# Long cross attentions: one score product per head pair from three stacked parts, with key rows spread through a DRAM buffer

**Profile.** The page is one execution under the profiler, slowest core; times in us unless marked ns, Lnnn a source line. Parts: engine busy times, 40 slices in busy tenths (PEclk is TensorE's granted clock), DMA queues, the critical chain, the costliest instruction groups (busy, mean ns, idle before and its releaser), DMA issues.

```text
span 2818.5 us, 48076 instructions
## 1 busy us (share of the span) xinstructions
PE 2528.5 (90%) x19822; PEld 1921.7 (68%) x19822; DVE 1601.2 (57%) x3267; ACT 1171.9 (42%) x1943; POOL 296.9 (11%) x266
## 2 busy tenths in 40 slices
PE   6999999898898878769889999978997999999768
PEld 3788888555455457458678888856996777777435
DVE  5655663253352536457577777745665766666332
ACT  3333333123222322333256666633443666666421
POOL 1221121000000000110121211100003111111000
PEclk9999999899999989879989999987998999999769
DMA  3000000201001011022110010011211010000132
GB/s 122 24 24 24 24 24 31 72 11 52 22 30 52 1 45 57 23 83 90 46 48 25 25 49 25 2 61 61 90 46 47 25 48 25 25 25 2 60 128 97
DMA packets 74638, 124.76 MB, mean 44 GB/s; under 512 B 5652, under 2 KB 56118, under 8 KB 74423
## 3 DMA queue, kind: packets, MB, share of 16 engines
q1 hardware_dynamic: 74424, 121.69, 12.5%
HBM read 121.16 MB, written 0.52 MB: 43 GB/s over the span
## 4 chain that ended last, share of the span: by engine, by line
PE 62%; issue 17%; DVE 13%; ACT 4%; DVEq 2%; POOL 1%; DMA 1%; POOLq 0%; SPq 0%; ACTq 0%
PE ps L1369 7%; PE ps L870 7%; PE ps L1346 5%; PE ps L888 4%; PE ps L855 4%; PE ps L813 3%; PE ps L856 3%; PE ps L243 2%; PE ps L1758 2%; PE ps L839 2%; PE ps L251 2%; PE ps L1740 2%; PE ps L366 2%; PE ps L1357 1%; PE ps L830 1%
## 5 line engine op out<-in xcount | busy, mean ns | idle before, releaser
L870 PE MATMUL ps<-consts,w 128*128 128x128 f32 (+1 forms) x1664 | 279.1, 281 | 31.1 <-DVE w L1145 15.8
L1137 DVE TENSOR_REDUCE scratch<-ps 128x1 f32<-128x512 f32 (+1 forms) x512 | 262.2, 568 | 41.7 <-PE ps L856 38.9
L1074 ACT ACTIVATE w<-ps 128x512 f32<-128x512 f32 x256 | 153.0, 597 | 275.9 <-PE ps L870 275.9
L1079 ACT ACTIVATE w<-ps,scratch 128x512 f32<-128x512 f32 (+1 forms) x384 | 256.2, 704 | 25.2 <-DVE scratch L1139 18.8
L1145 DVE COPY w<-ps 128x512 f32<-128x512 f32 (+1 forms) x256 | 125.0, 488 | 229.4 <-PE ps L870 228.9
L366 PE MATMUL ps<-rounded 128*128 128x512 f32 x984 | 237.9, 400 | 16.4 <-DVEq L482 12.6
L870 PEld LDWEIGHTS ps<-consts,w 128*128 128x128 f32 (+1 forms) x1664 | 195.3, 140 | 79.3 <-issue 36.9
L366 PEld LDWEIGHTS ps<-rounded 128*128 128x128 f32 x984 | 187.2, 193 | 60.5 <-DVEq L482 12.7
L1369 PE MATMUL ps<-scratch 128*128 128x256 f32 (+2 forms) x896 | 205.4, 383 | 0.0
L855 PE MATMUL ps<-rounded,hT_rounded 128*128 128x512 f32 (+1 forms) x512 | 202.0, 394 | 2.9 <-POOL rounded L1001 2.4
L813 PE MATMUL ps<-rounded 128*128 128x512 f32 (+1 forms) x768 | 187.7, 383 | 9.7 <-DVE rounded L1116 9.7
(11 more groups left out here) (367 smaller groups left out, 4264.5 us busy)
## 6 DMA issues: line engine op xcount, KB each, us to landing
scratch<-in_ctxT SPq DMA_DIRECT2D x32, 801.0 KB, 5.5
w<-in_w_l SPq DMA_DIRECT2D x16, 1024.0 KB, 7.5
scratch<-in_ctx SPq DMA_DIRECT2D x24, 512.0 KB, 5.5
w<-in_w_l SPq DMA_DIRECT2D x16, 512.0 KB, 4.4
w<-in_w_l SPq DMA_DIRECT2D x27, 256.0 KB, 3.1
scratch<-in_w_l SPq DMA_DIRECT2D x6, 1024.0 KB, 13.3
w<-in_fc_w SPq DMA_DIRECT2D x8, 512.0 KB, 4.6
w<-in_mproj_w SPq DMA_DIRECT2D x4, 1024.0 KB, 7.7
```

The source lines that it names most:

```text
L870: ins = pe.transpose(ps[0:n, 4, i * P:(i + 1) * P], self.p[J % 2][:, kt * P:kt * P + n], ident)
L1074: act.activation(o, i, ACT.Copy).then_inc(self.pT_act, 1)
L1079: act.activation(self.p[J % 2][:, a:z], ps[:, 0:4, :].rearrange("p a b -> p (a b)")[:, a:z], ACT.Exp, bias=self.st[:, J % 2:J % 2 + 1]).th ...
L1137: dve.tensor_reduce(part[:, c:c + 1], bank(c, self.WIDTHS[c]), AX.X, ALU.max)
```

**Old kernel.**

| what | value |
|---|---|
| median of 3 runs | 2818.08 us (2817.22 to 2819.08) |
| the profiled execution's own time | 2820.54 us |
| its span in the profile | 2818.5 us |
| TensorE matmul (PE) busy | 2528.5 us, 90% |
| weight load (PEld) busy | 1921.7 us, 68% |
| VectorE (DVE) busy | 1601.2 us, 57% |
| ScalarE (ACT) busy | 1171.9 us, 42% |
| GpSimd (POOL) busy | 296.9 us, 11% |
| transfers of the kernel's queue, share of the 16 DMA engines | 12.5% |

**Computes.**

```python
# layer 2: q = layernorm(x) [8, 64, 256], k = v = ctx [8, 1601, 256]
Q = _split(q @ Wq.T, N_HEADS)
K = _split(k @ Wq.T, N_HEADS)
V = _split(v @ Wq.T, N_HEADS)
scores = jnp.einsum('bhqd,bhkd->bhqk', Q, K) / jnp.sqrt(jnp.asarray(d_k, Q.dtype))
attn = jax.nn.softmax(scores, axis=-1)
out = jnp.einsum('bhqk,bhkd->bhqd', attn, V)
...
return out @ Wo.T
# layer 3 is the same with Wq, Wk, Wv and the biases bq, bk, bv, bo
```

**Patch.** The scores of a unit become one product over 96 partitions: for one head pair, 32 rows of high keys, 32 of low keys and 32 of high keys again stand against high, high and low queries. A slice of keys comes out of the projection with four head pairs on 128 partitions, so its rows have to change partitions. For that every slice is written to DRAM as a high and a low part (two DMAs), read back as three blocks of 32 partitions (three DMAs), and copied by GpSimd into `stacks`, four copies a slice. The queries take the same way once per half, and are read back per sample and half. In the shared attention ScalarE first copies the slice from PSUM (`kept`), GpSimd rounds it to the high part, and the values are transposed from `kept`, where before they were products of the stacks with a folding matrix. In the biased attention ScalarE writes the high part itself. Slices of the biased attention become 402, 400, 400 and 400 keys wide (512, 512, 512 and 66 before, and still in the shared one). The context is loaded in four pieces a sample in place of two, the values have one buffer in place of two in the shared attention, and the order of the work on GpSimd and SyncE is written out slice by slice.

```diff
             def pe_scores(self, pe, b, j, which):
-                J, m, pair = self.J(b, j), j // 4, j % 4
+
+                J, m = self.J(b, j), j // 4
                 for c in which:
+                    a, w = self.span(c)
                     if J:
                         pe.wait_ge(self.exp_done, 3 * J - 2 + min(c, 2))
...
-                    quad, at = 2 * m + pair // 2, (pair % 2) * 2 * S
-                    keys = self.stacks[:, quad, a:a + w]
-                    pe.matmul(bank(c, w), self.q_all[:, quad, at:at + 2 * S], keys, start=True, stop=False)
-                    pe.matmul(bank(c, w), self.q_low[:, quad, at:at + 2 * S], keys, start=False, stop=True)\
-                        .then_inc(self.s_psum, 1)
+                    if j % 4 == 0:
+                        pe.wait_ge(self.k_stacked, self.K(b, m, self.slice_of(a + w - 1)) + 1)
+                        pe.wait_ge(self.q_blocks, 2 * self.U(b) + m + 1)
+                    pe.matmul(bank(c, w), self.q_all[0:self.ROWS, j, :], self.stacks[0:self.ROWS, j, a:a + w],
+                              start=True, stop=True).then_inc(self.s_psum, 1)
...
+            def sp_stack(self, sp, b, m, c):
+
+                w = self.cuts[c][1]
+                n = self.K(b, m, c)
+                for part, (ready, source) in enumerate(((self.k_hi, own(self.high[n % 2])), (self.k_lo, self.low))):
+                    sp.wait_ge(ready, n + 1)
+                    sp.dma_start(self.k_dram[n % 2, part, :, 0:w], source[:, 0:w]).then_inc(self.k_stored, 16)
+                if n:
+                    sp.wait_ge(self.k_stacked, n)
+                sp.wait_ge(self.k_stored, self.STORED * (n + 1))
+                for block, part in enumerate((0, 1, 0)):
+                    sp.dma_start(self.rows[32 * block:32 * block + 32, :, 0:w],
+                                 self.k_dram[n % 2, part, :, 0:w].rearrange("(i d) c -> d i c", i=4))\
+                        .then_inc(self.k_moved, 16)
...
+            def pool_high(self, pool, b, m, c):
+                if not self.shared:
+                    return
+                w = self.cuts[c][1]
+                n = self.K(b, m, c)
+                pool.wait_ge(self.k_kept, n + 1)
+                if n >= 2:
+                    pool.wait_ge(self.k_stored, self.STORED * (n - 1))
+                pool.tensor_copy(self.high[n % 2][:, 0:w], self.kept[n % 2][:, 0:w]).then_inc(self.k_hi, 1)
+
+            def pool_stack(self, pool, b, m, c):
+                a, w = self.cuts[c]
+                n = self.K(b, m, c)
+                pool.wait_ge(self.k_moved, self.MOVED * (n + 1))
+                for i in range(4):
+                    ins = pool.tensor_copy(self.stacks[0:self.ROWS, 4 * m + i, a:a + w],
+                                           self.rows[0:self.ROWS, i, 0:w])
+                ins.then_inc(self.k_stacked, 1)
...
             def pool(self, pool, s):
...
+                last = (0, 1, 0)
                 for b in range(B):
-                    if b:
-                        self.pool_x(pool, b)
-                    for m in range(K2):
-                        self.pool_q(pool, b, m)
+                    for j in range(self.nj):
+                        k = self.slots(b, j)[0]
+                        if last[0] < B:
+                            self.pool_stack(pool, *last)
+                        if j == 0 and b:
+                            self.pool_q(pool, b, 1)
+                        if j == 4 and b + 1 < B:
+                            self.pool_q(pool, b + 1, 0)
+                        if k[0] < B:
+                            self.pool_high(pool, *k)
+                        if j < 4 and b + 1 < B:
+                            self.pool_x(pool, b + 1, j)
+                        last = k
...
             def act_k(self, act, b, m, c, at):
-                a, w = self.span(c, "k")
-                act.wait_ge(self.k_psum, 8 * self.U(b) + 4 * m + c + 1)
-                for half in range(2):
-                    rows_ = slice(64 * half, 64 * half + 64)
-                    o, i = self.stacks[rows_, 2 * m + half, a:a + w], ps[rows_, at, 0:w]
-                    if self.biased:
-                        ins = act.activation(o, i, ACT.Identity, bias=cols[rows_, self.bk(m)])
-                    else:
-                        ins = act.activation(o, i, ACT.Copy)
-                ins.then_inc(self.k_hi, 1)
+                a, w = self.cuts[c]
+                n = self.K(b, m, c)
+                act.wait_ge(self.k_psum, n + 1)
+                if self.shared:
+                    if n >= 2:
+                        act.wait_ge(self.v_psum, n - 1)
+                    act.activation(self.kept[n % 2][:, 0:w], bank(at, w), ACT.Copy).then_inc(self.k_kept, 1)
+                    return
+                if n:
+                    act.wait_ge(self.k_stored, self.STORED * n)
+                act.activation(self.high[n % 2][:, 0:w], bank(at, w), ACT.Identity, bias=cols[:, self.bk(m)])\
+                    .then_inc(self.k_hi, 1)
...
             def dve_k(self, dve, b, m, c, at):
-                a, w = self.span(c, "k")
-                dve.wait_ge(self.k_hi, 8 * self.U(b) + 4 * m + c + 1)
...
+                w = self.cuts[c][1]
+                n = self.K(b, m, c)
+                dve.wait_ge(self.k_hi, n + 1)
+                if n:
+                    dve.wait_ge(self.k_stored, self.STORED * n)
+                high, o = own(self.high[n % 2])[:, 0:w], self.low[:, 0:w]
...
```

More of the change, by code:

```diff
@@ new lines, in __init__ @@
+                    XSEM["queries"] = nc.dram_tensor("cross_queries", (2, P, K2, N), F32)
+                self.k_dram, self.q_dram = XSEM["keys"].ap(), XSEM["queries"].ap()
+                (self.prepared, self.q_psum, self.q_ready, self.q_moved, self.q_blocks, ctx_even, ctx_odd, self.x_hi,
+                 self.x_lo, self.k_psum, self.k_kept, self.k_hi, self.k_lo, self.k_stored, self.k_moved, self.k_stacked, self.v_psum,
+                 self.v_kept, self.pv_psum, self.pv_copied, self.rows_psum, self.rows_taken, self.oT_final,
+                 self.y_ps) = (XSEM[n] for n in names)
@@ L755, in __init__ @@
+                self.loaded = (ctx_even, ctx_odd)
                 self.s_psum, self.max_ready, self.exp_done, self.pT_psum, self.pT_act, self.pT_dve = UNIT
                 W = self.WIDE
+                widths = (CHUNK, CHUNK, CHUNK, W - 3 * CHUNK) if shared else (402, 400, 400, 400)
+                self.cuts = [(sum(widths[:c]), w) for c, w in enumerate(widths)]
+                wide = widths[0]
                 self.VG = HG * self.VH + (HD - 1 if shared else 0)
                 self.VW = 2 * self.VG
-                nw = K2 if shared else 2 * K2
+                nw, nv = (1, 1) if shared else (2, 2)
@@ L761, in __init__ @@
                 ends = []
[L762 to L769, removed]
@@ L770, in __init__ @@
-                self.xT = {"hi": xhi, "lo": xlo}
+                xlo, xhi, self.stacks, qhi, qlo, whi, *high = carve(
+                    (K2, W), (K2, W), (H // 2, W), (K2, N), (K2, N), (nw * K2, D), *([] if shared else [(wide,)]),
+                    memory=cross_rounded, ends=ends)
+                assert ends[0] <= CROSS_ROUNDED
+                *self.v, self.st, self.rden, self.q_rows, self.more = carve(
+                    *[(KT * self.VW + HD,)] * nv, (64,), (2 * S,), (4, S), ((5 if shared else 0) * CHUNK,),
+                    start=ends[0])
@@ L778, in __init__ @@
                                        for g in range(K2)])
-                flat = "p a b -> p (a b)"
-                self.p = [w1[i].rearrange(flat)[:, 0:KEYS] for i in range(2)]
-                self.pT = [w2[i].rearrange(flat)[:, 0:KT * P].rearrange("p (t r) -> p t r", t=KT) for i in range(2)]
                 self.oT = hn[:, :, :].rearrange("p t d -> p (t d)").rearrange("p (k n) -> p k n", k=K2)
                 spare = x0[:, :, :].rearrange("p t d -> p (t d)")
-                self.acc = spare[:, 0:8 * S]
-                self.rden = spare[:, 8 * S:10 * S]
+                self.acc, spare = spare[:, 0:8 * S], spare[:, 8 * S:16 * S]
+                turned = 2 * KEYS
+                parts = turned + 2 * KT * P
+                self.p = [w_all[:, i * KEYS:(i + 1) * KEYS] for i in range(2)]
+                self.pT = [w_all[:, turned + i * KT * P:turned + (i + 1) * KT * P]
+                           .rearrange("p (t r) -> p t r", t=KT) for i in range(2)]
+                piece = lambda memory, i, at=0, n=1: memory[:, at + i * wide:at + (i + n) * wide]
+                if shared:
+                    self.high, self.low = [piece(w_all_rounded, i, parts) for i in range(2)], piece(w_all, 2, parts)
+                    self.kept, rows_ = [spare, piece(self.more, 4)], piece(self.more, 0, 0, 4)
+                else:
+                    self.high, self.low, rows_ = high * 2, piece(spare, 0), piece(w_all, 0, parts, 4)
+                self.rows = rows_.rearrange("p (i c) -> p i c", i=4)
             def U(self, b):
@@ L823, in pe_v @@
```

(166 more changed lines are left out.)

174 lines of the change are left out of this document (78 added, 96 removed).

**Forecast.** TensorE was taken to set the pace in both long cross attentions before; after, a serial ring through DRAM bounds the shared one. 2818 + 256 - 55 + 55 gives about 3075 us, range 2940 to 3200.

**Effect.** Change in run time: +10.1%.

With the change the kernel takes 3103.47 us (3099.98 to 3106.14, 4 runs) against 2818.58 us (2817.22 to 2819.91, 4 runs): 1.101 times the time before, 95% interval 1.0992 to 1.1027. It is 285 us slower; the spans of the two profiled executions differ by 282.0 us (3100.5 and 2818.5). The forecast was 3075 us, slower.

The account below looks back on a forecast made before the run.

Parts of the forecast that it names:

- a serial ring: Shared attention: GpSimd copies slice n before rounding slice n+1, so rounding, low part, store, reads and copies follow serially.
- One turn for a slice of 512 keys: Shared attention: rounding 0.68, low part 0.69, store 3.0, reads 4.2, copies 2.7, semaphores 0.4, together 11.7 us.
- from the low store to the reads: Shared attention: storing a slice to DRAM takes 3.0 us, since 256 KB land in 3.0 us.
- three reads: Shared attention: reading a slice back from DRAM in three transfers takes about 4.2 us.
- four copies: Shared attention: GpSimd's four copies of a slice into the stacks take 2.7 us.
- The slice of 66 keys: Shared attention: the 66-wide slice takes about 6 us, against 11.7 us for a wide one.
- the mean unit: Shared attention: with the query blocks a head pair takes about 10.4 us in the mean, against 6.4 before.
- the shared term: Shared attention: 64 pairs times 4.0 us more each adds 256 us.
- A gain of 55 us: Biased attention: the second score pass goes, 0.9 us times 64; the row buffer ring of 6.3 us stays about TensorE's 6.6.
- longer starts and late last slices: Both attentions: four slices through DRAM before the first full scores, and late last slices of each half, give back about 55 us.
- The other side: Both attentions: transfers and copies overlap, TensorE keeps the pace, 128 pairs less 0.9 us each, about 2705 us; faster 0.11.

**Why the prediction was right.**

**Slower, and by how much.** The forecast was slower, by 257 us, because the keys of the shared attention would pass a serial ring. Measured: 285 us slower. The mechanism is the one forecast. GpSimd copies slice n into the stacks before it rounds slice n+1, and waits for the reads of slice n ahead of both; so rounding, low part, store, read and copy of one slice all end before the next slice starts. The shared attention went from 6.68 to 10.33 us a unit (one head pair), 230 of the 282 us by which the profiled spans differ. With GpSimd's two calls exchanged, and nothing else, the kernel took 2936.7 us, 167 less; with only the first sample's keys sent through DRAM (the other samples' scores then use these) it took 2763 us. So the main cause is the way of the keys through DRAM in a serial ring, and 167 of the 285 us came from the order of two calls on GpSimd alone.

**The parts of the ring, and luck.** One turn for a slice of 512 keys was put at 11.7 us, and the turn that was read step by step took 11.5 without the query blocks (12.47 with them). Three parts were off and nearly cancelled: from the low store to the reads 2.5 (forecast 3.0, from 256 KB loads), three reads 5.4 (forecast 4.2), four copies 2.25 (forecast 2.7, from a cast that averaged 1.36 us for 1024 columns in the kernel before; after the change a copy of 512 columns took 0.61). The slice of 66 keys needed 7.3 to 9.4 us, where about 6 was forecast, but the turn behind it was shorter than a full one, 9.4 to 11.4 us. So the mean unit, 10.33 against the forecast 10.4, came out that close by luck. The Trainium skill, page "DMA: Bandwidth & Descriptors", section "Two DMAs through the same engine are not ordered", says that a transfer which reads what another writes has to wait for the other's completion, the same queue being no substitute. The trace shows both completions in the ring, 2.48 us from the low store's issue to the reads' and 5.39 from there to the copies; no run here issued the reads without that wait.

**A term that was mis-sized: the unit before.** The forecast compared with one interval of 6.4 us; the mean unit before was 6.68, since one unit of each sample took 7.6 and most others 6.3 to 6.9. So the shared term came out at 230 us, not 256.

**The step that failed: the biased attention.** A gain of 55 us was forecast there, from the score pass that goes, and 55 us were to be given back by longer starts and late last slices over both attentions, so zero in sum. The gain was nearly there: with only the first sample's keys sent through DRAM the biased attention took 418 us, 47 less than before. The give-back was too small: with all keys sent it took 502 us, 83 more than that, and the starts added 15 us (8.6 ahead of the shared attention, 6.6 between the two), 98 in all where 55 stood. The last slice of each half is projected one and a half units before its scores and takes 11.5 us to the stacks, so the first unit of a sample took 8.4 to 10.5 us and the first of the second half 10.9 to 12.6; away from these places the third, seventh and eighth units of a sample fell from about 7.5 us to 6.7 or 6.9. The biased attention lost 37 us instead of gaining; with the starts this term is about 52 us where zero stood. Leaving the last slices out of the spread took 58 us from the biased attention, leaving out as many second slices only 11; so lateness, far more than throughput, made that loss. The two errors, -26 and +52, make 26 of the 28 us by which the forecast was short; that they have opposite signs is luck too.

**The other side.** The case against was that transfers and copies overlap enough for TensorE to keep the pace, about 2705 us. With the later samples' keys not sent at all the kernel took 2763 us, 54 less than before, with the first sample still at the slow pace. So the gain of the changed work on the engines is real, and hidden; how much of it is the single product's own was not measured.

**What stays open.** After the exchange of the two calls the kernel is still 4% slower than before: the shared attention takes 486 us, 66 more than before, and the biased one, which the exchange leaves as it is, 506, 41 more. In the shared one the copies of 512-wide slices follow each other after 8.7 us in the mean, and the reads of a slice start only when the one row buffer is copied out; behind the first sample the last three units of most samples take 5.5 to 6.4 us, and the first of each half 7.4 to 11. Whether the rate of the row buffer or the lateness of the slices makes that wait is not shown; a second row buffer was not tried.

**What to carry to other kernels.**

When a change sends data out and back for the next round, write down for each engine what it waits for in program order: a wait for slice n that stands ahead of the first step of slice n+1 joins all latencies into one ring, and two buffers elsewhere (here for the high parts and in DRAM) do not open it. Here it showed in the profile as a longer stage with every engine well below full (TensorE's products 69%, the other engines and the DMA engines at most 42%). For data needed at a fixed place, compare the whole latency of its way with the lead it has, not only the rate: in the biased attention 11.5 us against one and a half units of 6.7 cost more than the changed work on the engines saved.

**What the runs showed of the hardware that was not expected.**

Stores of 256 KB to DRAM landed in 2.1 us in the serial ring, and in 3.2 us with GpSimd's two calls exchanged, where the reads of the slice before and context loads are issued just ahead of them, at a DMA share of 0.59 in place of 0.42. Stores of 33 KB went from 1.7 to 4.2 us, more than the large ones, so it is not their own bytes that took the time. The Trainium skill, page "DMA: Bandwidth & Descriptors", section "Anatomy of one DMA", gives a fit for transfers that GpSimd issues, 2.0 us plus the bytes at 436 GB/s; by it, as an estimate, 256 KB take 2.6 us, between the two measurements, which SyncE issued.

The mean granted clock of TensorE in the shared attention, between its levels of 1.2 and 2.4 GHz, was 1.00 of full speed before, with PE busy 97% of the stretch; 0.79 after, with PE busy 69%; 0.88 with the calls exchanged (79%); and 0.96 with the spread left out after the first sample (89%). It followed the idle time of TensorE in these four runs; no run tells what it cost by itself.
